# Attention block on eight cores: layer-norm roots and tiles move between engines, the low part of the transposed tokens comes from a transposition

## The edit

The Newton steps of the four chunks go from VectorE to GpSimd, as five dependent small operations for each chunk, and VectorE's share of the normalised tiles goes to ScalarE: each chunk is now two tiles on GpSimd and two on ScalarE (in the last chunk one on VectorE, one on GpSimd, two on ScalarE). The silu of the modulation is made from exp, with three small operations on VectorE. `zt_low` is no longer a difference that GpSimd takes from a staged copy: `zv_low` is taken chunk by chunk, TensorE transposes it in 16 transpositions, and ScalarE copies the result. The last two chunks of it are transposed inside step 0. The maxima of the start (8 of them now) are interleaved with the chunks, and the order of ScalarE's and TensorE's work in the start is new.

```diff
-START_UNITS = UNITS_H + 1
-UNITS_BY_STEP = [3] + [4] * 5 + [3] * 2 + [2] * (STEPS - 8)
+START_UNITS = UNITS_H
+UNITS_BY_STEP = [4] * 6 + [3] * 2 + [2] * (STEPS - 8)
...
-NORM_BY = [["dve", "pool", "pool", "pool"]] * (KEY_CHUNKS - 1) + [["dve", "dve", "pool", "pool"]]
+NORM_BY = [["pool", "pool", "act", "act"]] * (KEY_CHUNKS - 1) + [["dve", "pool", "act", "act"]]
...
-START_FILLS = {"mods": 0, "bk_first": 4, "m_first": 5, "own": 2, "bk0": 1, "q0": 7, "z0": 0, "m0": 3, "z1": 1, "mods2": 6,
-               "z2": 2, "z3": 3, "q1": 6, "m1": 7}
-BETWEEN = {2: "z2", 3: "z3", 6: "q1"}
-START_AUX = (AUX, AUX + 1, START_FILLS["q0"])
+START_FILLS = {"mods": 0, "bk_first": 4, "own": 2, "m_first": 5, "z0": 0, "q0": 7, "z1": 1, "z2": 2, "bk0": 6, "z3": 3,
+               "m0": 6, "low0": 0, "q1": 6, "low1": 1, "mods2": 7, "m1": 7, "low2": 2, "low3": 3}
+START_AUX = (AUX, AUX + 1)
...
             wk_pairs(0)
+            wq_pairs(0)
             rows_in(1)
-            wq_pairs(0)
             rows_in(2)
...
-            for t in norm_tiles["pool"]:
-                pool.wait_ge(shift_ok, t // 4 + 1)
-                pool.tensor_scalar(z_aug[:, t, 1:P], x[:, t, 1:P], rstd[:, t:t + 1], shift[:, t:t + 1], ALU.mult, ALU.add
-                                   ).then_inc(normed["pool"], 1)
-            for n in range(KEY_CHUNKS):
-                cols = slice(BANK * n, BANK * (n + 1))
-                pool.wait_ge(staged, n + 1)
-                pool.tensor_tensor(zt_low[:, cols], staging(n), zt_high[:, cols].bitcast(F32), ALU.subtract
-                                   ).then_inc(zt_low_ok, 1)
-            pool.wait_ge(zv_high_ok, 1)
-            pool.tensor_tensor(zv_low[:, :, :], z_aug[:, :, :], zv_high[:, :, :].bitcast(F32), ALU.subtract
-                               ).then_inc(zv_low_ok, 1)
+            def chunk_root(n):
+                tiles = slice(4 * n, 4 * n + 4)
+                r, w, v, minus = (a[:, tiles] for a in (rstd, newton, half_var, shift))
+                pool.wait_ge(half_ok, n + 1)
+                pool.wait_ge(root_ok, n + 1)
+                pool.tensor_tensor(w, r, r, ALU.mult).then_inc(chunk_steps, 1)
+                pool.tensor_scalar(minus, mv[:, tiles, 0], -1.0, None, ALU.mult).then_inc(chunk_steps, 1)
+                pool.wait_ge(chunk_steps, CHUNK_OPS * n + 1)
+                pool.tensor_tensor(w, w, v, ALU.mult).then_inc(chunk_steps, 1)
+                pool.wait_ge(chunk_steps, CHUNK_OPS * n + 3)
+                pool.tensor_scalar(w, w, 1.5, None, ALU.add).then_inc(chunk_steps, 1)
+                pool.wait_ge(chunk_steps, CHUNK_OPS * n + 4)
+                pool.tensor_tensor(r, r, w, ALU.mult).then_inc(chunk_steps, 1)
+                pool.wait_ge(chunk_steps, CHUNK_OPS * n + 5)
+                pool.tensor_tensor(minus, minus, r, ALU.mult).then_inc(chunk_steps, 1)
+            def normalise(n):
+                pool.wait_ge(chunk_steps, CHUNK_OPS * (n + 1))
+                for t in [t for t in norm_tiles["pool"] if t // 4 == n]:
+                    pool.tensor_scalar(z_aug[:, t, 1:P], x[:, t, 1:P], rstd[:, t:t + 1], shift[:, t:t + 1], ALU.mult, ALU.add
+                                       ).then_inc(normed["pool"], 1)
+            def values_low(n):
+                tiles = slice(4 * n, 4 * n + 4)
+                pool.wait_ge(zv_high_ok, n + 1)
+                pool.tensor_tensor(zv_low[:, tiles, :], z_aug[:, tiles, :], zv_high[:, tiles, :].bitcast(F32), ALU.subtract
+                                   ).then_inc(zv_low_ok, 1)
+            chunk_root(0)
+            normalise(0)
+            chunk_root(1)
+            normalise(1)
+            values_low(0)
+            chunk_root(2)
+            normalise(2)
+            chunk_root(3)
+            normalise(3)
+            for n in range(1, KEY_CHUNKS):
+                values_low(n)
...
-            act.preload_act_table_set("silu_and_others")
+            act.preload_act_table_set("natural_log_exp_and_others")
             act.wait_ge(c_in, 16)
-            act.activation(silu_c[:, 1:2], silu_c[:, 0:1], ACT.Silu).then_inc(silu_c_ok, 1)
-            act.wait_ge(silu_c_ok, 1)
-            act.wait_ge(consts, 1)
-            act.activation(c_wide[:, :], ones[:, :], ACT.Copy, scale=silu_c[:, 1:2]).then_inc(c_wide_ok, 1)
+            act.activation(silu_c[:, 1:2], silu_c[:, 0:1], ACT.Exp, scale=-1.0).then_inc(exp_c_ok, 1)
...
-            act.preload_act_table_set("natural_log_exp_and_others")
+            def normalise(n):
+                act.wait_ge(chunk_steps, CHUNK_OPS * (n + 1))
+                for t in [t for t in norm_tiles["act"] if t // 4 == n]:
+                    act.activation(z_aug[:, t, 1:P], x[:, t, 1:P], ACT.Identity, bias=shift[:, t:t + 1], scale=rstd[:, t:t + 1]
+                                   ).then_inc(normed["act"], 1)
+            def turned_tokens(n):
+                act.copy(zt_high[:, BANK * n:BANK * (n + 1)], filled_by(f"z{n}")).then_inc(act_took, 1)
+            def turned_lows(n):
+                act.copy(zt_low[:, BANK * n:BANK * (n + 1)], filled_by(f"low{n}")).then_inc(act_took, 1)
+            def values_high(n):
+                for by, tiles in norm_tiles.items():
+                    act.wait_ge(normed[by], len([t for t in tiles if t < 4 * (n + 1)]))
+                act.wait_ge(consts, 6)
+                act.copy(zv_high[:, 4 * n:4 * n + 4, :], z_aug[:, 4 * n:4 * n + 4, :]).then_inc(zv_high_ok, 1)
+            def later_modulation():
+                bank = filled_by("mods2")
+                act.copy(mods[:, 2:3], bank[:, 0:1])
+                act.add(mods[:, 3:4], bank[:, 1:2], 1.0)
+                act.copy(gate_rows[:, :], bank[:, P:3 * P]).then_inc(act_took, 1)
             act.wait_ge(consts, CONST_EPS)
             chunk_root(0)
+            modulation()
             act.wait_ge(zeroed, 1)
             key_weights(slice(0, 1), filled_by("bk_first")[:, 0:P], act_took)
-            chunk_root(1)
-            query_key_weights(slice(0, 1), filled_by("m_first")[:, 0:2 * P], act_took)
+            normalise(0)
             bank = filled_by("own")
             act.activation(a_own[:, :], bank[:, 0:OWN], ACT.Identity, bias=mods[:, 0:1], scale=mods[:, 1:2]).then_inc(act_took, 1)
+            query_key_weights(slice(0, 1), filled_by("m_first")[:, 0:2 * P], act_took)
+            turned_tokens(0)
+            start_queries(0)
+            act.activation(c_wide[:, :], ones[:, :], ACT.Copy, scale=silu_c[:, 1:2]).then_inc(c_wide_ok, 1)
+            chunk_root(1)
+            values_high(0)
+            normalise(1)
             chunk_root(2)
+            turned_tokens(1)
+            normalise(2)
+            chunk_root(3)
+            turned_tokens(2)
+            values_high(1)
+            normalise(3)
             key_weights(slice(1, 4), filled_by("bk0")[:, 0:3 * P], act_took)
-            start_queries(0)
-            chunk_root(3)
-            def turned_tokens(n):
-                act.copy(zt_high[:, BANK * n:BANK * (n + 1)], filled_by(f"z{n}")).then_inc(act_took, 1)
-            def stage(n):
-                act.copy(staging(n), start_bank(f"z{n}")).then_inc(staged, 1)
-            turned_tokens(0)
+            turned_tokens(3)
+            values_high(2)
             query_key_weights(slice(1, 2), filled_by("m0")[:, 0:2 * P], act_took)
-            turned_tokens(1)
-            stage(0)
-            bank = filled_by("mods2")
-            act.copy(mods[:, 2:3], bank[:, 0:1])
-            act.add(mods[:, 3:4], bank[:, 1:2], 1.0)
-            act.copy(gate_rows[:, :], bank[:, P:3 * P]).then_inc(act_took, 1)
-            stage(1)
-            for n in range(2, KEY_CHUNKS):
-                turned_tokens(n)
-                stage(n)
-            for by, tiles in norm_tiles.items():
-                act.wait_ge(normed[by], len(tiles))
-            act.wait_ge(consts, 6)
+            values_high(3)
+            turned_lows(0)
             start_queries(1)
-            act.copy(zv_high[:, :, :], z_aug[:, :, :]).then_inc(zv_high_ok, 1)
+            turned_lows(1)
+            later_modulation()
             query_key_weights(slice(2, 4), filled_by("m1"), act_took)
...
-                if s < 2:
-                    act.wait_ge(zt_low_ok, 2 * (s + 1))
-                else:
+                if s >= 2:
                     wait_low(act, s - 2)
                 act.activation(probs[:, s % 2, :], psum[:, SCORE + 2 * (s % 2):SCORE + 2 * (s % 2) + 2, :]
                                .rearrange("p a n -> p (a n)"), ACT.Exp, scale=DH ** -0.5).then_inc(expd, 1)
+                if s == 0:
+                    turned_lows(2)
+                    turned_lows(3)
...
+                tiles = range(4 * n, 4 * n + 4)
+                dve.wait_ge(x_in[n], 16)
+                statistics(tiles, x)
+                means(n + 1, tiles).then_inc(mv_ok, 1)
                 if n == 0:
+                    dve.wait_ge(exp_c_ok, 1)
```

(148 more changed lines are left out.)

6 lines of the change are left out of this document (removed).

## The computation

```python
# x: 2048 x 128, 16 heads of 64, 8 experts of 256 units, top 2
mod = (_silu(L0_c) @ L0_wmod).reshape(1, 6, 1, -1)        # sa, ca, ga, sb, cb, gb
h = _layernorm(x) * (1 + ca) + sa
x = x + ga * attention(h, W_qkv, W_out)                    # softmax(q k^T / 8) v, then W_out
h = _layernorm(x) * (1 + cb) + sb
x = x + gb * ffn(h, Wg, W1, W2, W3)                        # mixture of the two best experts
```

## Baseline

| quantity | value |
|---|---|
| time, median of 3 runs | 287.02 us (286.91 to 287.13) |
| time of the profiled execution | 286.95 us |
| span of its slowest core | 285.4 us (cores: 284.1 to 285.4) |
| granted TensorE clock | 1.00 of full speed |
| TensorE matmul busy | 267.3 us (94%), 1427 instructions |
| VectorE busy | 208.5 us (73%) |
| ScalarE busy | 178.0 us (62%) |
| GpSimd busy | 86.5 us (30%) |
| chain that ended last, by engine | TensorE 87%, DMA 3%, VectorE 3%, issue 3%, ScalarE 2% |

### One profiled run, no edit

The page is one execution under the profiler, slowest core; times in us unless marked ns, Lnnn a source line. Parts: engine busy times, 40 slices in busy tenths (PEclk is TensorE's granted clock), DMA queues, the critical chain, the costliest instruction groups (busy, mean ns, idle before and its releaser), DMA issues.

```text
span 285.4 us, 5087 instructions; the slowest of 8 cores (284.1 to 285.4 us)
## 1 busy us (share of the span) xinstructions
PE 267.3 (94%) x1427; PEld 226.5 (79%) x1427; DVE 208.5 (73%) x384; ACT 178.0 (62%) x226; POOL 86.5 (30%) x113
## 2 busy tenths in 40 slices
PE   1497999989999999999999999999999999998986
PEld 1285789978878888888888888888888899996766
DVE  4587865686878668868888888889888544566871
ACT  2676665555665675576556766666666677754661
POOL 5268576760000000000000699999500000000210
PEclk9999999999999999999999999999999999999999
DMA  5950000000000000000039100000000000000000
GB/s 154 240 105 3 0 0 2 0 4 0 0 2 1 0 2 1 0 2 0 0 92 288 65 0 3 0 0 3 1 0 2 1 0 2 0 3 0 0 5 20
DMA packets 3875, 7.16 MB, mean 25 GB/s; under 512 B 620, under 2 KB 2440, under 8 KB 3464
## 3 DMA queue, kind: packets, MB, share of 16 engines
q1 hardware_dynamic: 3848, 6.84, 8.7%
HBM read 6.69 MB, written 0.13 MB: 24 GB/s over the span
## 4 chain that ended last, share of the span: by engine, by line
PE 87%; DMA 3%; DVE 3%; issue 3%; ACT 2%; SPq 1%; DVEq 0%; ACTq 0%
PE psum L1179 11%; PE psum L1314 10%; PE psum L1313 10%; PE psum L1315 10%; PE psum L1345 10%; PE psum L1346 10%; PE psum L1355 10%; DMA wk<-wk_dram 3%; PE psum L1108 3%; PE psum L1253 2%; PE psum L1096 2%; PE psum L1102 1%; DVE max_parts L842 1%; PE psum L1241 1%; PE psum L1430 1%
## 5 line engine op out<-in xcount | busy, mean ns | idle before, releaser
L842 DVE TENSOR_REDUCE max_parts<-psum 128x1 f32<-128x512 f32 x128 | 86.7, 689 | 33.9 <-PE psum L1179 31.1
L667 ACT ACTIVATE probs<-psum 128x1024 f32<-128x1024 f32 x63 | 64.8, 1028 | 63.9 <-PE psum L1315 62.6
L356 DVE TENSOR_TENSOR p_low<-probs,p_high 128x1024 fp32r<-128x1024 f32 x58 | 74.8, 1289 | 10.3 <-ACT p_high L672 9.5
L672 ACT CAST p_high<-probs 128x1024 fp32r<-128x1024 f32 x63 | 66.3, 1053 | 8.8
L1313 PE MATMUL psum<-q_high,zt_high 128*128 128x512 f32 (+1 forms) x160 | 59.8, 373 | 0.0
L1314 PE MATMUL psum<-q_low,zt_high 128*128 128x512 f32 (+1 forms) x160 | 55.7, 348 | 0.0
L1315 PE MATMUL psum<-q_high,zt_low 128*128 128x512 f32 (+1 forms) x160 | 55.6, 348 | 0.0
L1345 PE MATMUL psum<-p_high,zv_high 128*128 128x512 f32 (+1 forms) x160 | 53.4, 347 | 0.0
L1346 PE MATMUL psum<-p_high,zv_low 128*128 128x512 f32 (+1 forms) x160 | 53.4, 347 | 0.0
L1179 PE MATMUL psum<-zt_high,q_high 128*128 128x512 f32 x128 | 51.0, 401 | 1.7 <-DVE max_parts L842 1.3
L1355 PE MATMUL psum<-p_low,zv_high 128*128 128x512 f32 (+1 forms) x160 | 40.4, 350 | 0.0
(11 more groups left out here) (146 smaller groups left out, 287.6 us busy)
## 6 DMA issues: line engine op xcount, KB each, us to landing
w<-w_dram SPq DMA_DIRECT2D x3, 1024.0 KB, 10.7
x<-x_dram SPq DMA_DIRECT2D x4, 256.0 KB, 4.0
wv<-wv_dram SPq DMA_DIRECT2D x1, 512.0 KB, 11.0
wout_pairs<-wout_dram SPq DMA_DIRECT2D x2, 256.0 KB, 9.7
wmod<-wmod_dram SPq DMA_DIRECT2D x1, 256.0 KB, 8.8
wk<-wk_dram SPq DMA_DIRECT2D x1, 256.0 KB, 9.4
wq_t<-wq_t_dram SPq DMA_DIRECT2D x1, 256.0 KB, 10.1
wk<-wk_dram SPq DMA_DIRECT2D x1, 192.0 KB, 8.6
```

Of the source, the lines that this page charges most:

```text
L356: engine.tensor_tensor(p_low[:, s % SLOTS, :], probs[:, s % 2, :], p_high[:, s % SLOTS, :].bitcast(F32), ALU.subtract).then_inc(low_ok[by], 1)
L667: act.activation(probs[:, s % 2, :], psum[:, SCORE + 2 * (s % 2):SCORE + 2 * (s % 2) + 2, :] .rearrange("p a n -> p (a n)"), ACT.Exp, scal ...
L672: act.copy(p_high[:, s % SLOTS, :], probs[:, s % 2, :]).then_inc(high_ok, 1)
L842: dve.tensor_reduce(max_parts[:, g % 2, n:n + 1], aux_bank(work), AX_X, ALU.max).then_inc(aux_taken, 1)
```

## Forecast, written ahead of the run

With TensorE all but full from the first step, step 0's start bounds the kernel: 3.7 us later, plus 1.5 us waiting in step 0, less 1 us, gives 287.0 + 4.2 = 291.2 us, range 288.2 to 293.8.

## Timing with the edit

New time over old: 1.0394, so slower.

| quantity | before | after |
|---|---|---|
| time, median (lowest to highest) | 287.07 us (286.91 to 287.67, 4 runs) | 298.56 us (298.12 to 298.78, 4 runs) |
| ratio, after to before | | 1.0394, 95% interval 1.0375 to 1.0413 |
| span of the slowest core | 285.4 us | 297.0 us |
| first score product of step 0 on that core | 27.21 us | 34.83 us |
| the same, mean of the 8 cores | 26.57 us | 34.54 us |

The kernel became 11.5 us slower where 4.2 were forecast. First the cores of the kernel after: two ran at the full TensorE clock throughout, six did not.

A forecast was written before the change was run, and what follows sets the result against it.

The forecast's parts named there:

- the 1.0 that it took off: Whole kernel: 1 us subtracted from the 5.2 us sum, since the chain of estimates probably stacks too many latencies.
- first queries and chunk 0 some 3 us forward, since ScalarE changes no table: Start: the first queries and chunk 0 come some 3 us earlier, as ScalarE changes no table there.
- 3.3 us a chunk from 14.6 us on, so chunk 3 is transposed at 24.5: Start: each later chunk is a 3.3 us round trip of ScalarE's root, five GpSimd operations (1.5 us), tiles, transposition, low part.
- the last six maxima from about 23.5, at 0.64 us each: Start: VectorE, queued behind its one tile of chunk 3, takes six maxima from about 23.5 us, 0.64 us each.
- ScalarE's nine takes behind chunk 3, 5.4 us, to 29.9: Start: after chunk 3 ScalarE has nine takes, about 0.6 us each; m1 adds 1.0, so step 0 begins at 30.9.
- about 1.5 us more waiting in step 0, for two more copies on ScalarE: Step 0: ScalarE takes the exp, then low2 and low3 (0.68 us each) before step 1 may score: about 1.5 us.

## Afterwards

### Why the prediction was wrong

The forecast was a slower kernel, 291.2 us in a range of 288.2 to 293.8; it took 298.56. The direction and the outline were right: the chunks became round trips between ScalarE and GpSimd, and TensorE, nearly full from step 1 on, passed the later start on to the end. Of the 11.6 us between the slowest cores 7.4 were missing from the forecast: 3.9 in the start (7.6 where it had 3.7), 1.7 in step 0 (3.2 where it had 1.5), the 1.0 that it took off, and 0.8 behind step 1. The start failed by the clock, the pace of the chunks, the last maxima, and the way from them to step 0, where the forecast followed the wrong engine.

**The main cause.** The start before the first attention step grew by 7.6 of the 11.6 us (first score product at 34.83 us on the slowest core, 27.21 before); in the mean of the cores it is 8.0 us, of which 4.8 lie before the end of the last of the row maxima and 3.1 behind it. Its largest single part that a run showed is the work taken off VectorE: with the Newton steps and ScalarE's half of the tiles on VectorE (in each chunk its own tile of before and one that had been GpSimd's), and all else as in the change, the kernel was 2.5% slower than before in place of 3.9%, so that move costs 4.1 us, about 3 of them at full clock (cores at full clock ended at 291.5 to 292.0 us against 294.8). The Newton steps alone gave 298.66 us, 3.5% slower than before on its chip. Putting the weights, the modulation and the low parts into another order on top of both moves gave 1.6%, another 2.6 us; the last 4.7 us no run took away. The work went off an engine that then stood idle. These are two stretches of core 1, before and after: bounds, length, busy us of TensorE, weight load, VectorE, ScalarE and GpSimd (with instructions), clock, DMA share and GB/s.

```profile
14.00:26.00 12.00, 9.82 (x51) 7.19 (x50) 11.08 (x38) 9.39 (x21) 9.61 (x13) 1.00 0.31 65
```

```profile
14.00:34.00 20.00, 11.42 (x53) 8.68 (x53) 7.90 (x18) 11.83 (x30) 10.74 (x27) 1.00 0.19 36
```

VectorE was busy for 11.08 of 12 us before and for 7.90 of 20 after, while the chunks' round trip went through ScalarE's tiles (two in 0.88 us, where VectorE did three in 0.86) and GpSimd's five dependent steps (0.36 us apart, against 0.27 with the steps put back on VectorE).

**Step "first queries and chunk 0 some 3 us forward, since ScalarE changes no table".** On core 1 chunk 0 was transposed 4.0 us earlier (11.31 against 15.27) and the first queries' products began 1.8 earlier (12.16 against 13.93). The table load that is gone took 1.28 us, so it is a part of this only. It gained nothing at the end, as chunk 1 did not follow.

**Step "3.3 us a chunk from 14.6 us on, so chunk 3 is transposed at 24.5".** The chunks came 3.99 and 3.45 us apart at full clock, and chunk 3 at 26.19: 1.7 us missing. The first root was issued at 15.04 rather than 14.6. The five steps took 1.64 us (15.77 to 17.41) where 1.5 were allowed; ScalarE's root and the waits between the engines had no term of their own. GpSimd's low part of chunk 0 does stand ahead of chunk 2's steps, as forecast (18.46 to 19.72).

**Step "the last six maxima from about 23.5, at 0.64 us each".** They ran from 24.89 to 30.42 us, 5.5 us and not 3.8. They were priced as if each product stood ready, but TensorE had the transposition of chunk 3 and two sets of weights queued between them, and VectorE waited for it three times, 1.5 us together on core 1.

**Step "ScalarE's nine takes behind chunk 3, 5.4 us, to 29.9" (a take copies a result out of its bank).** This was the wrong chain. ScalarE was not the last: it was busy with them for 4.91 us, but in 7.42 (25.98 to 33.40 on core 1), as it waited 1.23 us for the second queries' products, which stand behind the last maximum on TensorE, and 1.24 us for the modulation's products, which waited for VectorE's low part of the first queries (they share a bank), which VectorE takes only after its last maximum. From the end of that maximum to step 0 this took 3.87 us, where before the change it took 0.90. Taking that low part and the modulation early, and nothing else, brought step 0 to 33.3 us on average from 34.5, and the kernel to 3.0% slower than before; part of that is the clock, which was not low in step 0 on any core of that run.

**Step "about 1.5 us more waiting in step 0, for two more copies on ScalarE".** At full clock it was 1.70 us, so the size held by luck, as more than half of it had another cause, and on the slowest core it was 3.19. With the last two low parts copied ahead of step 0 the distance to step 1 fell from 4.25 to 3.50 us, where it had been 2.55 before the change. The remaining 0.95 is, by the trace, a fourth maximum in step 0, which the forecast gave no term: VectorE needs 0.69 us for each, and TensorE waited for it. No run took that maximum out.

**What was left out: the clock.** TensorE stood still for 4.58 us ahead of chunk 1 (14.17 to 18.75 on core 1), where before it was busy for 3.6 to 4.0 of the 4 us from 14 to 18 on every core. On six of eight cores the granted clock then was 0.50 for about 10 us, that is 1.2 in place of 2.4 GHz, and on five it was low again across step 0, which took them 5.2 to 5.7 us to the next step in place of 4.25. The slowest core ended at 297.0 us, the two at full clock at 294.8, 2.2 us apart. The 1 us that the forecast took off for latencies counted twice had no ground in any row; the waits were too few, not too many.

**What the runs leave open.** The order of the queues matters as much as the engines. With the Newton steps and ScalarE's tiles on VectorE and the orders changed (weights ahead of the later chunks, modulation and low parts early) the kernel still was 1.6% slower than before, 4.7 us. Of this 0.95 us is the fourth maximum by the traces, and step 0 began 2.3 us later in the mean and 3.1 on the last core; 1.3 us of that lay behind the last maximum, where the last eight low tiles are now turned. How much of it the added low-part copies and transpositions cause, and what makes the cores spread by 2.6 us at step 0, was not tried; neither was the change with the split of tiles as it stood before, nor the silu by exp alone.

One price was there to be had. The Trainium skill, page "ScalarE: Activation LUTs", section "What ACT_TABLE_LOAD costs", gives an ACTIVATE with immediate scale and bias 186 ns plus 0.833 ns an element, and 93 ns for each pointer operand. For 127 elements with a scale and a bias by pointer that is an estimate of 478 ns; the trace agrees with its median of 485 ns. These are the rows of the kernel after on core 1, by the tile that they write (duration ns min/median/max, first and last start):

```profile
L601 ACT ACTIVATE z_aug<-x,shift,rstd x8: 477/485/492, 10.2 to 25.4; 128x127 f32<-128x127 f32 x8
L460 POOL TENSOR_SCALAR z_aug<-x,rstd,shift x7: 450/462/517, 8.7 to 25.0; 128x127 f32<-128x127 f32 x7
...
L823 DVE TENSOR_SCALAR z_aug<-x,mv,rstd x1: 347/347/347, 24.6 to 24.6; 128x127 f32<-128x127 f32 x1
```

### What to carry to other kernels

Before work is taken off an engine, look whether that engine is the one that the stage waits for: here VectorE, though busy for 11.08 of 12 us of the start before, lost work and then idled, while ScalarE, which feeds every hand-over, got more. A chain that crosses two engines for each chunk costs its hand-overs as often as there are chunks, and work placed in one gap of an in-order queue can push out the next link, so repairs need not add up: three that each brought the first step forward by 1.2 to 1.6 us brought 0.8 together, with a fourth that only moved work ahead of it. When a forecast follows the busiest queue to its end, also follow who frees each bank; the last long wait here was for a bank, which another engine took late in its own queue.

### What the runs showed of the hardware

The granted clock of TensorE differed from core to core: under one program, in one execution, two cores kept 1.00 and six fell to 0.50 for about 10 us after nearly the same idle stretch. On core 1 TensorE was busy for 0.17 us from 14 to 18 us and 1.94 from 18 to 22, and still kept its clock (columns as in the two stretches of core 1 above).

```profile
14.00:18.00 4.00, 0.17 (x1) 0.00 (x0) 0.51 (x5) 2.39 (x7) 1.59 (x7) 1.00 0.91 164
18.00:22.00 4.00, 1.94 (x6) 1.25 (x6) 1.29 (x2) 1.63 (x5) 3.36 (x11) 1.00 0.05 13
```

Core 0, with the same work, had 0.50 from 20 to 28 us; both stretches are in its rows.

```profile
20.00:24.00 4.00, 1.94 (x7) 1.25 (x7) 1.29 (x2) 1.85 (x5) 2.49 (x11) 0.50 0.01 2
24.00:28.00 4.00, 4.00 (x15) 3.27 (x15) 2.23 (x4) 3.17 (x7) 2.32 (x5) 0.50 0.00 0
```

The first fall cost little, as TensorE waited then anyway: from chunk 1's transposition to step 0 it took 15.9 to 16.2 us on the six cores and 15.5 on the two, and step 0 began at 34.83 us on core 0 and at 34.29 on core 1. The second, in step 0, cost 1.5 us there, as TensorE was the engine that all waited for. It went with the way from the last maximum to step 0, on which TensorE stood idle for 1.2 us: in the four kernels that had it (the change, and those with the Newton steps moved, with the roots earlier, with steps and tiles on VectorE) 9 of 32 cores were low in step 0, and in the five kernels where that way was shorter or filled with transpositions none of 40 was. Why it then came on some cores only is open. The Trainium skill, page "TensorE: Matmul & The Clock Gate", section "Part 1: The HAM clock gate", describes the default as throttled, with activity releasing it; by that rule a start with holes risks the low clock, and the six cores agree, while the two others show that it need not happen.
